# Routed-expert tiles: rows as fp16 halves by a transposing DMA, second product with weights stationary

## The chip, the cores and the metric

One core of one Trainium2 chip. The metric is the device time of the whole program in microseconds (us); the profiler's record of one execution is what the rows are read from. The core's engines run one program each, in order: TensorE (PE; its weight loads are shown as PEld), VectorE (DVE), ScalarE (ACT), GpSimd (POOL) and SyncE (SP, which issues most DMAs). They are coupled by semaphores only, and every wait is written by hand.

## The reference, cut to what matters

64 images of 196 patches and a text of 32 tokens give 64 x 229 = 14,656 tokens of 128 numbers. After the embedding comes a gated attention unit per image, and then a mixture of experts, in which the change lies:

```python
t = layernorm(h).reshape(-1, 128)                       # (T, 128)
hs = gelu(einsum('td,nfd->ntf', t, sw1) + sb1)          # 2 shared experts, F = 512
shared = einsum('ntf,ndf->td', hs, sw2) + sb2.sum(0)
probs = softmax(t @ gate_w.T + gate_b)                  # 8 routed experts
top_v, top_i = top_k(probs, 2)
cw = zeros_like(probs).at[arange(T)[:, None], top_i].add(top_v)
hr = gelu(einsum('td,efd->etf', t, rw1) + rb1)
oe = einsum('etf,edf->etd', hr, rw2) + rb2
out = h + shared + einsum('etd,te->td', oe, cw)
```

## The kernel before, in words

Products of fp32 values are made of fp16 halves: a = a_hi + a_lo, and a x b = a_hi x b_hi + a_lo x b_hi + a_hi x b_lo, three matmuls into one PSUM bank.

*Stages.* (1) `embed_and_attend` handles images in 32 pairs, one pair's period being some 15 to 18 us, with the work of several pairs interleaved. Its end for a pair is the second norm (`second_norm`), which writes the normalised rows as fp32 into `row_bufs`, with the token's number and its weight behind the 128 values (a row is `ROW` = 130 words). TensorE turns these rows into columns for the gate and for the shared experts (`x2_columns`); SyncE stores the rows in DRAM (`store_x2`), and GpSimd scatters each row by an indirect DMA to its slot in `slots_dram`, which is sorted by expert (`scatter_rows`). (2) The shared experts of pairs 0 to 17, and the rows' scatter to the slot of their second choice. (3) The tile stage: 122 tiles of 256 slots, each of one expert. (4) The shared experts of pairs 18 to 31, while the routed results are read back, weighted and added.

*The tile stage.* The loop over tiles is unrolled (`tiles`), and each engine runs its own `step(t)`. SyncE's `load_tile` brings the 256 rows to SBUF, two rows per partition, into one of eight buffers. In step t the engines do:

- TensorE: up products f = 0, 1 of tile t (`up`, three matmuls of 256 columns each, L1831 to L1833), the two fp32 transposes of tile t+2's rows (`transposes`, L1821), up products f = 2, 3, and the second product of tile t-2 (`down`): one matmul that writes the bias into the bank (L1846), then for each of four parts of F and two halves of the rows three matmuls of 128 columns (L1854 to L1856), the hidden values stationary, so that the result comes out as rows.
- ScalarE: four gelu (`gelu`, L1617), which wait for `up_done`; the high half of tile t+2's columns (`columns`, L1600); and the result of tile t-2, scaled by the token's weight, to `y_sb` (`out_y`, two instructions, L1608), which wait for `down_done`.
- VectorE: the hidden values' high half (`split`, L1743), the low half (L1745), the tokens' numbers as integers (`y_rows`, L1734), and the low half of tile t+2's columns (`columns_low`, L1750), which gives `x_ready`, for which the up products of t+2 wait.
- GpSimd: two indirect DMAs of the scaled rows of a tile to `y_dram` (`scatter_y`, L1526), which wait for `y_ready`.

A load of tile t waits until the rows of t-8 have been transposed, their numbers copied, and their result scaled (`x_tr`, `row_set`, `y_ready`). The down product of t waits for `hid_ready` of t and, for its bank, for `y_ready` of t-2.

## Time and profile before

| | us |
|---|---|
| median of 3 runs | 1407.85 |
| lowest and highest of them | 1403.8, 1413.64 |
| the profiled execution | 1415.41 |
| its span | 1413.7 |
| its tile stage (806 to 1272 us) | 466 |

The span is from the first to the last recorded instruction. Busy times are sums of durations on an engine; records on TensorE overlap, as its matmuls are pipelined, and "idle before" is the time an engine stood still ahead of a group of instructions, with what ended it behind an arrow. A wait put down to "remote" is one whose end no engine's just-ended instruction explains.

### The profile page before, as it was taken

How to read it: one execution, taken by the hardware profiler on the slowest of the kernel's cores; microseconds unless marked ns; L12 is line 12 of the kernel's file. 1: busy time of each engine (PE TensorE's matmuls, PEld its weight loads, DVE VectorE, ACT ScalarE, POOL GpSimd, SP SyncE). 2: the span in 40 equal slices, each digit the busy share in tenths (PEclk: the TensorE clock that was granted, in tenths of full speed). 3: DMA queues.
4: the chain of work that ended last, by engine and by line, in shares of the span. 5: the costliest groups of instructions: out<-in, count | busy, mean ns of one | idle time of the engine just before them, and what ended most of it. 6: DMA issues, size and time to landing. Idle time of an engine off the chain costs nothing.

```text
span 1413.7 us, 32736 instructions
## 1 busy us (share of the span) xinstructions
PE 1231.0 (87%) x9758; PEld 918.7 (65%) x9758; DVE 1002.7 (71%) x2606; ACT 812.2 (57%) x1957; POOL 856.1 (61%) x808
## 2 busy tenths in 40 slices
PE   5998898889888888769986988888888888889998
PEld 3776676777767667635543577777777777774555
DVE  5787777777776766579865766655666666668998
ACT  2665555555644545445544466666666566667887
POOL 5346655566566555568876545666665666666654
PEclk9999999999999999989998999999999999999999
DMA  5333433333433321224453222222222222217998
GB/s 162 106 102 116 115 116 116 115 116 116 123 111 113 113 70 58 84 80 105 111 131 102 73 55 73 70 71 74 69 77 67 69 74 71 69 46 140 208 200 173
DMA packets 141691, 143.55 MB, mean 102 GB/s; under 512 B 21436, under 2 KB 120377, under 8 KB 141524
## 3 DMA queue, kind: packets, MB, share of 16 engines
q1 hardware_dynamic: 100500, 93.91, 24.3%
q0 software_dynamic: 36992, 40.97, 12.4%
q10 hardware_dynamic: 4032, 6.57, 1.8%
q8 instruction: 89, 1.46, 0.5%
q14 instruction: 78, 0.64, 0.2%
HBM read 86.37 MB, written 55.96 MB: 101 GB/s over the span
## 4 chain that ended last, share of the span: by engine, by line
PE 36%; issue 27%; POOL 20%; DVE 7%; ACT 5%; another core or an unknown queue 3%; DMA 1%; ACTq 0%; SPq 0%; POOLq 0%; DVEq 0%
POOL slots_dram L481 7%; PE bank L1831 4%; PE bank L1833 4%; PE bank L1832 3%; PE bank L1856 3%; POOL rstd L522 3%; PE bank L1855 2%; PE bank L1854 2%; PE bank L1234 2%; PE bank L1236 2%; PE bank L1235 2%; POOL rstd L528 2%; PE bank L1275 2%; PE bank L1276 2%
## 5 line engine op out<-in xcount | busy, mean ns | idle before, releaser
L1526 POOL DMA_INDIRECT y_dram<-y_sb,y_row x244 | 287.9, 1180 | 189.3 <-ACT y_sb L1608 82.0
L1617 ACT ACTIVATE gel_all<-bank,b 128x256 f32<-128x256 f32 x488 | 196.8, 489 | 90.9 <-remote 44.1
L1242 ACT ACTIVATE gel_all<-bank,b 128x458 f32<-128x458 f32 x256 | 154.6, 640 | 101.1 <-PE bank L1236 49.9
L1743 DVE CAST hid_all<-gel_all 128x1024 f16<-128x1024 f32 x122 | 88.6, 726 | 170.4 <-ACT gel_all L1617 156.3
L1854 PE MATMUL bank<-w_part_hi,hid_all 128*128 x976 | 171.7, 220 | 1.3 <-issue 1.2
L1856 PE MATMUL bank<-w_part_hi,hid_all 128*128 x976 | 170.8, 219 | 1.7 <-issue 1.4
L1855 PE MATMUL bank<-w_part_lo,hid_all 128*128 x976 | 170.7, 219 | 0.5 <-issue 0.3
L1831 PE MATMUL bank<-xT_r,w_part_hi 128*128 128x256 f16 x488 | 134.3, 275 | 40.5 <-DVE xT_r L1750 18.8
L481 POOL DMA_INDIRECT slots_dram<-row_bufs,slot_1st x128 | 130.5, 1020 | 37.6 <-issue 37.6
L1745 DVE TENSOR_TENSOR hid_all<-gel_all,hid_all 128x1024 f16<-128x1024 f32 x122 | 149.5, 1225 | 4.2
L1515 POOL DMA_INDIRECT slots_dram<-row_bufs,slot_2nd x104 | 124.7, 1199 | 36.5 <-issue 31.5
L1253 DVE TENSOR_TENSOR hid_all<-gel_all,hid_all 128x916 f16<-128x916 f32 x128 | 142.4, 1113 | 4.4
L1832 PE MATMUL bank<-xT_r,w_part_hi 128*128 128x256 f16 x488 | 133.8, 274 | 10.9 <-issue 10.9
L1833 PE MATMUL bank<-xT_r,w_part_lo 128*128 128x256 f16 x488 | 133.8, 274 | 7.9 <-issue 7.8
L1251 DVE CAST hid_all<-gel_all 128x916 f16<-128x916 f32 x128 | 89.3, 698 | 52.3 <-ACT gel_all L1242 38.0
L1608 ACT ACTIVATE y_sb<-bank,rows_r 128x128 f32<-128x128 f32 x244 | 78.9, 390 | 81.0 <-remote 65.6
L992 PE MATMUL bank<-xin,tokw 126*128 126x392 f32 (+1 forms) x320 | 115.9, 510 | 9.2 <-DMA tokw<-in_tokw_rest 8.4
L1100 PE MATMUL bank<-kern,v_sb 117*128 117x229 f32 (+1 forms) x512 | 117.6, 375 | 3.1 <-ACT v_sb L889 2.3
L1100 PEld LDWEIGHTS bank<-kern,v_sb 117*128 117x128 f32 (+1 forms) x512 | 99.6, 199 | 23.4 <-issue 11.0
L1535 POOL DMA_DIRECT2D scratch<-y_dram x64 | 79.3, 1932 | 46.6 <-DMA scratch<-y_dram 46.1
L1075 PE MATMUL bank<-xnT,uvw 128*128 128x458 f16 x288 | 74.2, 367 | 35.9 <-ACT v_sb L889 29.6
L1854 PEld LDWEIGHTS bank<-w_part_hi,hid_all 128*128 128x128 f16 x976 | 95.7, 98 | 5.5 <-issue 3.7
(192 smaller groups left out, 3163.3 us busy)
## 6 DMA issues: line engine op xcount, KB each, us to landing
xin<-in_xmain SPq DMA_DIRECT2D x32, 771.8 KB
rows_r<-slots_dram SPq DMA_DIRECT2D x122, 130.0 KB
x2r_dram<-row_bufs SPq DMA_DIRECT2D x32, 260.0 KB
x2t_dram<-x2T SPq DMA_DIRECT2D x32, 229.0 KB
row_bufs<-x2r_dram SPq DMA_DIRECT2D x26, 260.0 KB
x_cols<-x2t_dram ACTq DMA_DIRECT2D x28, 229.0 KB
stage<-in_ffn_w SPq DMA_DIRECT2D x20, 256.0 KB
xin<-in_xrest SPq DMA_DIRECT2D x32, 128.6 KB
```

The costliest lines, as they stand in the source:

```text
L481: pool.indirect_dma_start(out=slots_dram, in_=rows_1st[0:m, buf, c, :], in_offset=None, out_offset=bass.IndirectOffsetOnAxis(ap=slot_1st[0 ...
L1100: last = pe.matmul(av_bank[img][:, e * SEQ:(e + 1) * SEQ], v_sb[0:rows, img, c, e * P:(e + 1) * P], kern[0:rows, img, c, :], start=c == 0, ...
L1242: act.activation(self.gel[:, f // 2 % 2, f % 2, :], self.up_dst(k, f), ACT.Gelu, bias=self.b1[:, f:f + 1]).then_inc(self.gel_ready, 1)
L1526: pool.indirect_dma_start(out=y_dram, in_=y_sb[:, s, c, :], in_offset=None, out_offset=bass.IndirectOffsetOnAxis(ap=y_row[:, s, c:c + 1], ...
L1617: act.activation(gel[:, s8 % 2, f, :], up_bank[s8 % 2][half][:, (f % 2) * TILE:(f % 2 + 1) * TILE], ACT.Gelu, bias=of_expert(b1, SHARED * ...
L1745: dve.tensor_tensor(hid[:, s, 1], gel[:, s8 % 2], hid[:, s, 0], ALU.subtract).then_inc(hid_ready, 1)
L1831: pe.matmul(dst, hi, xT[:, s8 % 4, 0, :], start=True, stop=False)
L1832: pe.matmul(dst, hi, xT[:, s8 % 4, 1, :], start=False, stop=False)
L1833: last = pe.matmul(dst, lo, xT[:, s8 % 4, 0, :], start=False, stop=True)
L1854: pe.matmul(part, h_hi, w2_hi, start=False, stop=False)
L1855: pe.matmul(part, h_hi, w2_lo, start=False, stop=False)
L1856: last = pe.matmul(part, h_lo, w2_hi, start=False, stop=f == NF - 1 and c == TILE_CH - 1)
```

## The change

*Rows.* The second norm writes into a buffer of its own, `x2_rows`; ScalarE writes its fp16 high half (`halves_hi`) and VectorE the low half (`halves_low`) into the place of the 128 fp32 values in `row_bufs`. Stores and scatters wait for `rows_ready`, the transposes of stage 1 read `x2_rows`. Rows in DRAM keep their size.

*Loads.* `load_tile` issues two DMAs: a transposing one, of the 256 halves of each row straight into `xT` (now eight buffers), and one of the two words behind them into `tags`. Tile t's load waits for the up products of t-8 instead of their transposes. `transposes`, `columns` and `columns_low` are gone.

*The second product.* The weights are stationary and the hidden values move, 256 columns, 12 matmuls; the result comes out as columns. ScalarE copies it with the bias as a column added (`copy_y`) into `y_turn`, and in the next step TensorE turns it back to rows (`turn`, two fp32 transposes), from where ScalarE scales it into `y_sb` as before, a step later than before (`out_y` of t-3). The bias matmul is gone, and `b2` is loaded as eight columns. The last tiles' turns and copies stand between the first late pair's products.

```diff
+            for e in range(EXPERTS):
+                sp.dma_start(b2[:, NF * e:NF * e + 1], routed_b2[0:1, HID * e:HID * (e + 1)].rearrange("o d -> d o")).then_inc(b2_loaded, 16)
...
             def store_x2(b, parity, buf):
 
-                sp.wait_ge(x2_ready, b + 1)
+                sp.wait_ge(rows_ready, b + 1)
...
             def scatter_rows(b, g, buf):
                 pool.wait_ge(slots_up, g + 1)
-                pool.wait_ge(x2_ready, b + 1)
+                pool.wait_ge(rows_ready, b + 1)
...
+            def halves_low(b, buf):
+
+                dve.wait_ge(rows_hi, b + 1)
+                dve.tensor_tensor(rows_16[:, buf, :, HID:2 * HID], x2_rows[:, :, :], rows_16[:, buf, :, 0:HID],
+                                  ALU.subtract).then_inc(rows_ready, 1)
...
+                if reaches(b, 1):
+                    act.wait_ge(tr3_done, b)
+                    act.wait_ge(rows_ready, b)
                 for c in range(4):
-                    last = act.activation(rows_1st[:, buf, c, 0:HID], acc[:, bass.ds(4 * b + c, 1), :], ACT.Identity,
+                    last = act.activation(x2_rows[:, c, :], acc[:, bass.ds(4 * b + c, 1), :], ACT.Identity,
...
+            def halves_hi(b, buf):
+
+                act.wait_ge(x2_ready, b + 1)
+                act.activation(rows_16[:, buf, :, 0:HID], x2_rows[:, :, :], ACT.Copy).then_inc(rows_hi, 1)
...
-                to_columns(rows_1st[:, buf, :, 0:HID], tr3_done)
+                to_columns(x2_rows, tr3_done)
...
-                    sp.wait_ge(x_tr, t - TILE_BUFS + 1)
+                    sp.wait_ge(up_done, 2 * (t - TILE_BUFS + 1))
...
-                sp.dma_start(rows[:, b], slots_dram[bass.ds(at, TILE), :].rearrange("(c p) w -> p c w", p=P)
+                sp.dma_start(xT[:, b], slots_16[bass.ds(at, TILE), 0:2 * HID], transpose=True).then_inc(tile_in[b], 16)
+                sp.dma_start(tags[:, b], slots_dram[bass.ds(at, TILE), HID:].rearrange("(c p) w -> p c w", p=P)
...
-            def columns(t, s8):
-                act.wait_ge(x_tr, t + 1)
-                if reaches(t, 4):
-                    act.wait_ge(up_done, 2 * (t - 3))
-                act.activation(xT[:, s8 % 4, 0, :], tr_bank[s8 % 2][:, 0:TILE], ACT.Copy).then_inc(x_hi, 1)
-
             def out_y(t, s8):
 
-                act.wait_ge(down_done, t + 1)
+                act.wait_ge(y_turned, t + 1)
                 if reaches(t, Y_TILES):
                     act.wait_ge(y_out[s8], 2 * TILE_CH * (t - s8))
                 for c in range(TILE_CH):
-                    last = act.activation(y_sb[:, s8, c, :], down_bank[s8 % 2][:, c * HID:(c + 1) * HID], ACT.Copy,
-                                          scale=rows[:, s8, c, HID + 1:HID + 2])
+                    last = act.activation(y_sb[:, s8, c, :], tr_bank[s8 % 2][:, c * HID:(c + 1) * HID], ACT.Copy,
+                                          scale=tags[:, s8, c, 1:2])
                 last.then_inc(y_ready, 1)
+
+            def copy_y(t, s8, n):
+
+                e = experts.of(n, NF)
+                act.wait_ge(down_done, t + 1)
+                if reaches(t, 2):
+                    act.wait_ge(y_turned, t - 1)
+                act.activation(y_turn[:, s8 % 2, :], down_bank[s8 % 2][:, 0:TILE], ACT.Identity,
+                               bias=b2[:, bass.ds(e, 1)]).then_inc(y_col, 1)
...
-                if not (isinstance(t, int) and t + AHEAD >= TILES):
-                    columns(t + AHEAD, (s8 + AHEAD) % 8)
+                if reaches(t, LAG + 1):
+                    out_y(t - LAG - 1, (s8 - LAG - 1) % 8)
                 if reaches(t, LAG):
-                    out_y(t - LAG, (s8 - LAG) % 8)
+                    copy_y(t - LAG, (s8 - LAG) % 8, s8 % 4 - LAG)
...
-            def columns_low(t, s8):
-
-                dve.wait_ge(x_hi, t + 1)
-                dve.tensor_tensor(xT[:, s8 % 4, 1, :], tr_bank[s8 % 2][:, 0:TILE], xT[:, s8 % 4, 0, :],
-                                  ALU.subtract).then_inc(x_ready, 1)
...
-            def transposes(t, s8):
-                pe.wait_ge(tile_in[s8], 2 * (t - s8) + 16)
-                if reaches(t, 2):
-                    pe.wait_ge(x_ready, t - 1)
-                for c in range(TILE_CH):
-                    last = pe.transpose(tr_bank[s8 % 2][:, c * P:(c + 1) * P], rows[:, s8, c, 0:HID], ident[:, :])
-                last.then_inc(x_tr, 1)
-
             def up(t, s8, e, f):
                 if f == 0:
-                    pe.wait_ge(x_ready, t + 1)
+                    pe.wait_ge(tile_in[s8], 4 * (t - s8) + 32)
...
-                    pe.wait_ge(y_ready, t - 1)
+                    pe.wait_ge(y_col, t - 1)
                 else:
                     pe.wait_ge(early.acc_done, EARLY_PAIRS)
-                dst = down_bank[s8 % 2][:, 0:TILE_CH * HID]
-                pe.matmul(dst.rearrange("p (c d) -> p c d", d=HID), ones[:, :],
-                          b2[:, bass.ds(e, HID)].rearrange("p (c d) -> p c d", c=1).to_broadcast([P, TILE_CH, HID]),
-                          start=True, stop=False)
+                dst = down_bank[s8 % 2][:, 0:TILE]
                 for f in range(NF):
                     w2_hi, w2_lo = (w[NF + f][:, bass.ds(e, P)] for w in w_routed)
-                    for c in range(TILE_CH):
-                        part = dst[:, c * HID:(c + 1) * HID]
-                        h_hi, h_lo = hid[:, s, 0, f, c * P:(c + 1) * P], hid[:, s, 1, f, c * P:(c + 1) * P]
-                        pe.matmul(part, h_hi, w2_hi, start=False, stop=False)
-                        pe.matmul(part, h_hi, w2_lo, start=False, stop=False)
-                        last = pe.matmul(part, h_lo, w2_hi, start=False, stop=f == NF - 1 and c == TILE_CH - 1)
+                    pe.matmul(dst, w2_hi, hid[:, s, 0, f, :], start=f == 0, stop=False)
+                    pe.matmul(dst, w2_hi, hid[:, s, 1, f, :], start=False, stop=False)
+                    last = pe.matmul(dst, w2_lo, hid[:, s, 0, f, :], start=False, stop=f == NF - 1)
                 last.then_inc(down_done, 1)
+
+            def turn(t, s8):
+                pe.wait_ge(y_col, t + 1)
+                if reaches(t, 2):
+                    pe.wait_ge(y_ready, t - 1)
+                for c in range(TILE_CH):
+                    last = pe.transpose(tr_bank[s8 % 2][:, c * HID:(c + 1) * HID], y_turn[:, s8 % 2, c * P:(c + 1) * P], ident[:, :])
+                last.then_inc(y_turned, 1)
...
-                if not (isinstance(t, int) and t + AHEAD >= TILES):
-                    transposes(t + AHEAD, (s8 + AHEAD) % 8)
+                if reaches(t, LAG + 1):
+                    turn(t - LAG - 1, (s8 - LAG - 1) % 8)
                 up(t, s8, e, 2)
                 up(t, s8, e, 3)
                 if reaches(t, LAG):
```

## Rows read from the trace of the kernel before

**Rows 1.** Windows by stage: us, busy us and count by engine, clock, DMA share, GB/s.

```profile
40.00:591.00 551.00, 486.00 (x3150) 386.81 (x3149) 409.32 (x1639) 290.06 (x621) 311.89 (x325) 0.98 0.36 105
...
806.00:1272.00 466.00, 402.00 (x4794) 347.87 (x4793) 288.62 (x494) 292.33 (x857) 282.41 (x240) 0.99 0.26 69
1272.00:1414.00 142.00, 136.11 (x739) 72.54 (x737) 124.59 (x158) 109.09 (x254) 84.78 (x69) 1.00 0.92 180
```

**Rows 2.** Groups of instructions in the tile stage, 850 to 1250 us.

```profile
L1526 POOL DMA_INDIRECT y_dram<-y_sb,y_row x212 | 250.1, 1180 | 148.9 <-ACT y_sb L1608 75.7 <-issue 57.3 <-DVE y_row L1734 15.9
L1617 ACT ACTIVATE gel_all<-bank,b 128x256 f32<-128x256 f32 x424 | 170.9, 490 | 75.5 <-remote 38.6 <-PE bank L1833 33.2 <-issue 3.2
```

**Rows 3.** Waits in the tile stage, 850 to 1250 us: total us, times, longest.

```profile
POOL y_dram L1526 <- ACT y_sb L1608: 75.7, 35, 3.5
ACT y_sb L1608 <- remote: 63.9, 35, 3.3
...
ACT gel_all L1617 <- remote: 38.6, 20, 3.4
ACT gel_all L1617 <- PE bank L1833: 33.2, 40, 2.0
...
ACT y_sb L1608 <- PE bank L1856: 9.5, 13, 1.6
```

**Rows 4.** Waits in the last stage, 1272 to 1414 us.

```profile
ACT y_sb L1608 <- remote: 1.3, 1, 1.3
```

**Rows 5.** Timeline of the tile stage, 934.3 to 942.8 us, all engines.

```profile
934.95 0.97 POOL L1526 DMA_INDIRECT y_dram<-y_sb,y_row  x1 [2.05 <-ACT y_sb L1608]
...
935.82 0.38 PE L1821 MATMUL bank<-ident,rows_r 128*128 128x128 f32 x2
...
936.04 0.27 PE L1831 MATMUL bank<-xT_r,w_part_hi 128*128 128x256 f16 x1
...
936.53 0.84 ACT L1617 ACTIVATE gel_all<-bank,b 128x256 f32<-128x256 f32 x2 [0.17 <-issue]
936.59 0.27 PE L1833 MATMUL bank<-xT_r,w_part_lo 128*128 128x256 f16 x1
...
936.80 0.22 PE L1854 MATMUL bank<-w_part_hi,hid_all 128*128 x1
...
938.09 0.22 PE L1856 MATMUL bank<-w_part_hi,hid_all 128*128 x1
...
938.86 0.97 POOL L1526 DMA_INDIRECT y_dram<-y_sb,y_row  x1 [0.30 <-issue]
...
940.77 0.84 ACT L1617 ACTIVATE gel_all<-bank,b 128x256 f32<-128x256 f32 x2 [3.40 <-remote]
```

**Rows 6.** Timeline of ScalarE, 953.3 to 956.2 us, a step without a hold.

```profile
953.64 1.57 ACT L1617 ACTIVATE gel_all<-bank,b 128x256 f32<-128x256 f32 x4
955.07 0.42 ACT L1600 ACTIVATE xT_r<-bank 128x256 f16<-128x256 f32 x1
955.33 0.67 ACT L1608 ACTIVATE y_sb<-bank,rows_r 128x128 f32<-128x128 f32 x2
955.83 0.90 ACT L1617 ACTIVATE gel_all<-bank,b 128x256 f32<-128x256 f32 x2
```

**Rows 7.** Waits in the embed-and-attend stage, 150 to 560 us.

```profile
ACT row_bufs L910 <- DVE shift L717: 49.2, 21, 3.7
ACT v_sb L889 <- PE bank L1081: 44.4, 17, 4.4
```

**Rows 8.** Groups of instructions of the whole span, two 128x512 forms.

```profile
L1302 DVE TENSOR_TENSOR acc<-acc,bank 128x512 f32<-128x512 f32 x31 | 21.1, 680 | 0.6 <-PE bank L1294 0.6
...
L924 ACT ACTIVATE w_part_hi<-stage 128x512 f16<-128x512 f32 x16 | 10.1, 631 | 0.0
```

**Rows 9.** DMA issues of the tile loads: queue, count, KB each.

```profile
rows_r<-slots_dram SPq DMA_DIRECT2D x122, 130.0 KB
```

**Rows 10.** Timeline of SyncE's queue, 796 to 812 us.

```profile
799.38 8.66 SPq L1457 DMA_DIRECT2D rows_r<-slots_dram  x8
```

More of the change, by code:

```diff
@@ L551, in step @@
                     sum_text(j + 2)
-                if isinstance(i, int) and 2 <= i < 2 + B2_STEPS:
-                    sum_biases(i - 2)
+                if i == 2:
+                    sum_biases()
             gather_text(0)
@@ L833, in vector @@
             x2_low(b, 1)
+            halves_low(b, b % ROW_BUFS)
             top(b, 1)
@@ L1653, in scalar @@
                     if k == 0 and f == 3:
+                        copy_y(TILES - 1, (TILES - 1) % 8, (TILES - 1) % 4)
+                        out_y(TILES - 2, (TILES - 2) % 8)
+                    if k == 0 and f == 5:
                         out_y(TILES - 1, (TILES - 1) % 8)
@@ L1729, in y_rows @@
             def y_rows(t, s8):
-                dve.wait_ge(tile_in[s8], 2 * (t - s8) + 16)
+                dve.wait_ge(tile_in[s8], 4 * (t - s8) + 32)
                 if reaches(t, Y_TILES):
                     dve.wait_ge(y_out[s8], 2 * TILE_CH * (t - s8))
-                dve.tensor_copy(y_row[:, s8, :], rows[:, s8, :, HID]).then_inc(row_set, 1)
+                dve.tensor_copy(y_row[:, s8, :], tags[:, s8, :, 0]).then_inc(row_set, 1)
             def split(t, s8):
@@ L1755, in step @@
                 y_rows(t, s8)
-                if not (isinstance(t, int) and t + AHEAD >= TILES):
-                    columns_low(t + AHEAD, (s8 + AHEAD) % 8)
                 if t == 0:
                     early.accumulate(dve, EARLY_PAIRS - 1)
-            for t in range(AHEAD):
-                columns_low(t, t)
             tiles(dve, step)
@@ L1830, in up @@
                 hi, lo = (w[f][:, bass.ds(e, P)] for w in w_routed)
-                pe.matmul(dst, hi, xT[:, s8 % 4, 0, :], start=True, stop=False)
-                pe.matmul(dst, hi, xT[:, s8 % 4, 1, :], start=False, stop=False)
-                last = pe.matmul(dst, lo, xT[:, s8 % 4, 0, :], start=False, stop=True)
+                pe.matmul(dst, hi, xT[:, s8, 0, :], start=True, stop=False)
+                pe.matmul(dst, hi, xT[:, s8, 1, :], start=False, stop=False)
+                last = pe.matmul(dst, lo, xT[:, s8, 0, :], start=False, stop=True)
                 if f % 2 == 1:
@@ L1869, in step @@
                     early.turn(pe, EARLY_PAIRS - 1)
-                if not (isinstance(t, int) and t + AHEAD >= TILES):
-                    transposes(t + AHEAD, (s8 + AHEAD) % 8)
+                if reaches(t, LAG + 1):
+                    turn(t - LAG - 1, (s8 - LAG - 1) % 8)
                 up(t, s8, e, 2)
@@ L1881, in tensor @@
             pe.wait_ge(done.ws_done, WBLOCKS)
-            pe.wait_ge(done.b2_up, B2_STEPS)
             early.down(pe, EARLY_PAIRS - 1, 0)
@@ L1885, in tensor @@
             early.down(pe, EARLY_PAIRS - 1, 1)
-            for t in range(AHEAD):
-                transposes(t, t)
             for j in range(2, NJ):
@@ L1891, in tensor @@
             tiles(pe, step)
+            turn(TILES - 3, (TILES - 3) % 8)
             down(TILES - 2, (TILES - 2) % 8, (TILES - 2) % 4)
```

65 lines of the change are left out of this document (28 added, 37 removed).

## The prediction

> **What bounds the kernel now.** I read the windows by stage first [rows 1]. The reader should look at the TensorE column: 486 of 551 us busy in the embed-and-attend stage, 402 of 466 in the tile stage, 136 of 142 in the last stage. The last is bound by TensorE and the first nearly so. In the tile stage the 466 us are 122 tiles of 3.82 us, and TensorE's 402 looks like a bound, but a record of a matmul holds its pipeline: twelve up matmuls are 0.11 us apart and 24 down matmuls 0.056 apart while each shows 0.22 to 0.27 [rows 5]. What TensorE needs for one tile is 12 x 0.11 = 1.3, 24 x 0.056 = 1.3, two transposes 0.22 from their start to the next matmul's (935.82 to 936.04) and the bias matmul 0.10 (the 0.21 between 936.59 and 936.80 less one up matmul), so 2.96 us. No engine is full: ScalarE has four gelu of 0.49 by the mean, two scaled copies of 0.67 together and a copy of columns of 0.42, but they overlap: in a step that was not held up it is 2.36 us from the first gelu at 953.64 to the end of the last copy at 956.00 [rows 2, 6]; GpSimd has two scatters of 1.18 us with 0.30 between them, 2.96 us [rows 2, 5].
>
> So 3.82 is waits. The groups of waits come next [rows 3]: ScalarE waits for TensorE 145 us in 106 tiles, 1.37 us a tile, and 102.5 of it (0.97 a tile) is put down to "remote", that is, to no engine that had just ended. The timeline shows what that is [rows 5]. TensorE's second pair of up products ends at 936.86; the gelu that waits for it starts at 940.77, 3.9 us later, after 3.40 us of "remote", and in between GpSimd runs four scatters in a row (934.95 to 939.83). The last one's end and the wait's end are 0.9 us apart. There are 55 such waits of ScalarE in 106 tiles, up to 3.4 us long, and none of the waits for ScalarE or VectorE is put down so [rows 3]. In the last stage, nearly without scatters, such a wait is one of 1.3 us [rows 4]. I take it that **TensorE's semaphore updates are held while GpSimd issues scatters**. That is an inference from coincidence in time, not shown by a run.
>
> **The change, part by part.** The sum is made against the profiled execution, 1415.4 us, which is 7.6 us above the median of the three runs.
>
> Removed from the tile loop: the bias matmul (0.10 us TensorE), ScalarE's 0.42 us copy of columns [rows 6] and VectorE's subtraction behind it, and the wait of the next tiles' up products for those. The two transposes stay in number (of the result instead of the rows, 0.38 us for the pair in the trace, 0.22 from its start to the next up product at 936.04 [rows 5]). The second product is 12 matmuls of 256 columns for 24 of 128: 12 x 0.11 = 1.32 against 24 x 0.056 = 1.34, nothing. Added on ScalarE: one 128x256 copy with a bias column, by the 0.42 of the removed copy [rows 6] and the 0.49 of a gelu with bias [rows 2]; I take 0.48, the form with the bias. ScalarE's own work hence goes from 2.36 to about 2.45, TensorE's from 2.96 to 2.86, GpSimd's stays 2.96. None of these is the 3.82, so the busy times decide nothing; the order of waits does.
>
> *The order.* Before, ScalarE's copy of tile t's result is two steps behind its up products, and TensorE transposes rows two tiles ahead, so TensorE could be some two steps ahead of ScalarE and part of a late update was covered. After, TensorE in step t stops in front of the turn of t-3 until ScalarE has copied down product t-3 (its last work of step t-1); behind the turn are queued up products f2 and f3 of t and the down product of t-2. ScalarE's second gelu of t waits for f2 and f3, its scaled copies for the turn, its biased copy for the down product, and the next turn waits for that copy. This is a loop of one step: semaphore 0.10, turn 0.22, f2 and f3 6 x 0.11 = 0.66, the last one's pipeline 0.16, semaphore 0.10, and then ScalarE's chain: two gelu 0.72 (four take 1.43 from start to start [rows 6]), two scaled copies 0.57 (0.50 from start to start in that step, 0.83 where issue comes between [rows 5, 6]; I take a value near the lower), the biased copy to its end 0.48. That is 3.01 us; the two semaphores of 0.10 are an estimate, below the 0.17 of issue ahead of a gelu [rows 5]; at nothing the loop is 2.81. TensorE's own 2.86 with two stops and GpSimd's 2.96 are as long. So without any late update the step would be 3.0.
>
> *The late updates.* Each on this loop now delays everything, since no second step lies between. Price: between none, 3.01, and all that ScalarE waits for TensorE today, 3.01 + 1.37 = 4.38. I take today's "remote" part, 0.97 [rows 3], as the scatters stay the same in number and length: 3.98 a tile, against 3.82. The term is 122 x (3.98 - 3.82) = **+19 us**, its ends 122 x (3.01 - 3.82) = -99 and 122 x (4.38 - 3.82) = +68.
>
> *The loads.* A tile's load becomes a transposing DMA of 128 KB of halves and one of 8-byte tags. Today a load is 130 KB [rows 9], issued up to eight tiles ahead; it now may start when the result of t-8 is copied out, at step t-5, some 15 to 19 us ahead of its use. The stage moves 69 GB/s at a DMA share of 0.26 [rows 1], so a plain 128 KB takes about 0.49 us of all engines, and a step of 3.8 us bears eight times that. SyncE's second issue, 0.4 to 1.1 us more by the eight loads in 8.66 us [rows 10], stays far under the step. No row shows a transposing DMA: its cost lies between 0 (hidden) and the rival below. I take 0, as the nearest row has eight times its time.
>
> *The attend stage.* Each of 32 pairs gets a copy to fp16 on ScalarE, 128x512, as L924's 0.63, and a subtraction on VectorE, as L1302's 0.68 [rows 8]; the stores and scatters of rows wait for them. ScalarE has waits in this stage that cover its part (44.4 us for v, 49.2 for the shift, in 410 us [rows 7]), VectorE is busy 409 of 551 [rows 1], and TensorE, which sets the pace, waits for neither, as its columns still come from the unsplit rows. The two new waits of the second norm are on events of the pair before. But both engines are in order, and what stands behind the new work (the top choice on VectorE, scaled rows on ScalarE) starts later by it. Ends: 0 and 32 x (0.63 + 0.68) = +42; I take 0.2 us a pair, **+6 us**, nearer to the covered end as both engines have idle time in each pair of 17.2 us. If that cover is gone, it is the +42.
>
> *The rest.* Eight column DMAs of the bias and four GpSimd operations less, at the start, beside the loads of weights: 0. The last turns stand between the late pair's products, and the last scaled copy behind two more gelu: 0 to 3, I take **+2**.
>
> Sum: 19 + 6 + 2 = +27, that is 1442 for a profiled execution, and less the 7.6 **1435** as a median.
>
> **The rivals.** *A, faster: the late updates shrink.* If GpSimd's scatters come in twos, with idle time between, instead of fours [rows 5], each run holds fewer updates: the first scatter of a run delays nearly none, the third and fourth nearly all. The lockstep makes ScalarE hand out one tile at a time, so this could come. At a quarter of today's lateness the step is 3.01 + 0.24 = 3.25, the stage gets 122 x 0.57 = 70 shorter, with +8 for the rest: 1407.9 - 62 = **1346**. For it: GpSimd waits for ScalarE's copies today in 35 places only, 75.7 us for 212 scatters [rows 2, 3], and does several after each. Against it: two tiles of scatters are 5.9 us, and if it ever falls two tiles behind, fours come back. It decides where a tile's copies come out evenly.
>
> *B, no change.* The late updates cost 0.74 a tile, and the loop, which without them is 0.8 shorter than today's step, gives most of that back: 3.75, -8 for the stage, +8 for the rest: **1408**. That is the forecast with a quarter less lateness.
>
> *C, much slower: the transposing DMA becomes the bound.* From 3.8 us a tile on it sets the step, whatever else is done. At 6 us, twelve times a plain load, 122 x 2.2 = +266: **1674**. For it: the element is two bytes, and no row shows such a transfer. Against it: the factor needed is eight. The Trainium skill, "DMA: Bandwidth & Descriptors", section "Latency and other measured facts", states 261 GB/s for a transposing DMA of pieces that do not lie together, by which this one would take about 0.5 us (an estimate); by that the step would be what the loop makes it. No row here shows it.
>
> **How the numbers follow.** Forecast (slower, own range 1420 to 1478) 0.40; A 0.30; B 0.20; C 0.10. The price of lateness runs from -99 to +68, so the range goes from A's 1345 up to 1480, where the +68 with 6 and 2 ends (1407.9 + 76 = 1484); outside are C and the far end of A. A measurement of this kernel tells about 1% from no change (its three runs span 0.7%). Faster by over 1%: A and a sliver of B, 0.31; within 1%: the rest of B, 0.19; slower: the forecast and C, 0.50.
>
> **What would show it.** In the changed trace the step's period is about 3.98 us; ScalarE's waits on "remote" or TensorE, over 106 tiles, are 100 us or more, at the scaled and biased copies and the second gelu; TensorE waits at the turn for ScalarE's biased copy. GpSimd still runs scatters in fours: if in twos with gaps, A. The up products should not wait for a DMA; if they do, in every tile, C. The pair's period in the attend stage should be within 0.4 us of before, and no step should wait for the halves. I would be wrong if the late updates are not tied to scatters, if the loop has slack that I did not see (the turn could overlap with the up products queued ahead of it), or if a transposing DMA also slows the scatters beside it.

## The result and the profile after

The changed kernel takes 1421.45 us in the median of 26 runs against 1410.68 of the kernel before, a ratio of 1.0057 with an interval of 1.0033 to 1.0081, which is 8 us; the medians are 10.8 apart, because the ratio leaves out runs more than 1.5% above the fastest of the same kernel, four of the 26 and the profiled execution. The forecast was 27. That profiled execution of the changed kernel took 1430.86 us, so a second one of 1424.33 stands beside it below. The chips that the runs fell on are of two kinds: on two of them the kernel before has medians of 1409 and 1411 us (called A here, as the recorded result is by its 1410.68), on two others 1438 us (B). On B the two kernels gave 1.0129 (1.0069 to 1.0189; four runs of the changed one), 18 us.

One mark cuts the time into terms: the first gelu of a tile on ScalarE. A second, the subtraction of the columns of the 30th pair, stands for the embed-and-attend stage alone. "One tile" is the mean step from tile 8 to tile 117. From the timelines, in us (the execution of the kernel before on B, 1426.74, is 11 below its median there, so the difference of the two B rows is some 7 too large):

| execution | 30th pair | first gelu of a tile | first to last gelu | one tile | after it |
|---|---|---|---|---|---|
| before, A | 584.3 | 810.8 | 455.1 | 3.77 | 145.1 |
| changed, A, profiled | 567.8 | 793.8 | 487.0 | 4.07 | 145.6 |
| changed, A, again | 570.7 | 797.0 | 476.3 | 4.00 | 146.5 |
| before, B | 590.7 | 811.2 | 465.0 | 3.87 | 146.0 |
| changed, B | 582.5 | 802.8 | 497.3 | 4.13 | 147.5 |

So two terms work against each other. The tile stage is 21 to 32 us longer on A and 32 on B, where the forecast had 19. The embed-and-attend stage, with its added work, is 14 to 17 us *shorter* on A and 8 on B, where the forecast had 6 longer. One execution of the kernel before is a thin base for that: two others on A whose program is the same up to the tile stage (experiment 6) start it at 802.4 us both, with the 30th pair at 580.7 and 581.4. Against those the start is 5 to 9 us earlier, and the 30th pair 10 to 14. The rest is 0.5 to 1.5 us longer, forecast 2.

The windows of the changed kernel, columns as in [rows 1]:

```profile
40.00:591.00 551.00, 486.04 (x3209) 387.78 (x3207) 430.56 (x1702) 309.41 (x661) 315.35 (x330) 0.98 0.37 107
...
806.00:1272.00 466.00, 378.48 (x2973) 298.09 (x2971) 231.59 (x344) 296.45 (x800) 282.98 (x230) 0.94 0.31 66
```

In the first stage VectorE and ScalarE are busy 20 us more each, as costed, and TensorE is not: it has got through more of its program by 591 us. In the tile stage TensorE is busy 378 us for 402, at a granted clock of 0.94 for 0.99; in one step of it, 1007.4 to 1010.6 us, the granted clock was 0.50, which is the lower level of 1.2 GHz, and matmuls were 0.21 us apart for 0.11 at the full 2.4 GHz; TensorE had waited 1.9 us at the turn just before.

Groups of the tile stage, 850 to 1250 us, which answer to [rows 2]:

```profile
L1534 POOL DMA_INDIRECT y_dram<-y_sb,y_row x198 | 244.3, 1234 | 156.5 <-ACT y_sb L1610 94.0 <-issue 62.5
L1628 ACT ACTIVATE gel_all<-bank,b 128x256 f32<-128x256 f32 x395 | 164.8, 475 | 91.1 <-PE bank L1828 68.1 <-remote 14.2 <-issue 5.0
...
L1620 ACT ACTIVATE y_turn<-bank,b 128x256 f32<-128x256 f32 x98 | 47.1, 480 | 53.6 <-remote 29.2 <-PE bank L1845 22.5
L1853 PE MATMUL bank<-ident,y_turn 128*128 128x128 f32 x198 | 44.0, 305 | 73.7 <-ACT y_turn L1620 58.3 <-issue 11.9
```

The biased copy (L1620) takes 0.48 us, as forecast. Scatters are a little longer (1.23 for 1.18 us). The waits of the same stretch, which answer to [rows 3]:

```profile
POOL y_dram L1534 <- ACT y_sb L1610: 94.0, 37, 4.0
...
ACT gel_all L1628 <- PE bank L1828: 68.1, 93, 2.9
...
PE bank L1853 <- ACT y_turn L1620: 58.3, 38, 3.7
ACT y_turn L1620 <- remote: 29.2, 12, 3.7
ACT y_turn L1620 <- PE bank L1845: 22.5, 27, 1.5
...
ACT gel_all L1628 <- remote: 14.2, 12, 3.1
```

ScalarE's waits for TensorE, 68.1 + 14.2 + 29.2 + 22.5 = 134 us in 98 tiles, are 1.37 us a tile, what they were before. New is the PE row: TensorE stands at the turn (L1853) for the biased copy, which the forecast named. No wait of the up products for a load is in the list. On SyncE's queue a load is now two issues:

```profile
1000.59 1.21 SPq L1464 DMA_TRANSPOSE xT_r<-slots_dram  x1
1002.00 0.42 SPq L1465 DMA_DIRECT2D tags_r<-slots_dram  x1
```

That is 1.63 us of issue for a step of 4. Rival C is out: the load is hidden. The Trainium skill ("DMA: Bandwidth & Descriptors", section "Latency and other measured facts") states 261 GB/s for a transposing DMA of pieces that do not lie together, about 0.5 us for this load (an estimate). The trace agrees as far as that the load is hidden; no run here measured its bandwidth.

ScalarE in a stretch with a hold, columns as in [rows 6]:

```profile
999.78 0.63 ACT L1610 ACTIVATE y_sb<-bank,tags_r 128x128 f32<-128x128 f32 x2
1001.63 0.47 ACT L1620 ACTIVATE y_turn<-bank,b 128x256 f32<-128x256 f32 x1 [1.22 <-PE bank L1845]
1004.61 1.57 ACT L1628 ACTIVATE gel_all<-bank,b 128x256 f32<-128x256 f32 x4 [2.51 <-PE bank L1828]
...
1009.00 0.84 ACT L1628 ACTIVATE gel_all<-bank,b 128x256 f32<-128x256 f32 x2 [1.21 <-PE bank L1828]
```

The reader should see two things: the biased copy of 1001.63 waits 1.22 us for the down product, and then the next gelu waits 2.51 us for up products that TensorE had ended at 1000.88, ahead of that wait. Nothing of another step fills either.

### The profile page after: what moved, and what is told of

It is laid out like the page before. It is cut to its first block, busy times and chain, and to the rows that moved or that the text cites. A ratio compares the mean times of both kernels' runs of the same rounds, so it can differ in the third digit from the quotient of the medians.

```text
span 1429.1 us, 29902 instructions
## 1 busy us (share of the span) xinstructions
PE 1233.1 (86%) x8172; PEld 888.7 (62%) x8172; DVE 977.8 (68%) x2516; ACT 854.7 (60%) x1989; POOL 866.2 (61%) x803
## 4 chain that ended last, share of the span: by engine, by line
PE 41%; issue 24%; POOL 20%; ACT 8%; another core or an unknown queue 3%; DVE 2%; ACTq 1%; DMA 0%; POOLq 0%; SPq 0%; DVEq 0%
POOL slots_dram L476 7%; PE bank L1828 4%; PE bank L1242 3%; PE bank L1240 3%; PE bank L1241 3%; PE bank L1281 3%; PE bank L1282 3%; PE bank L1283 3%; PE bank L1853 3%; POOL rstd L506 3%; PE bank L1845 3%; PE bank L1826 3%; PE bank L1843 3%; PE bank L1827 3%
## 5 line engine op out<-in xcount | busy, mean ns | idle before, releaser
L1534 POOL DMA_INDIRECT y_dram<-y_sb,y_row x244 | 301.5, 1236 | 209.3 <-ACT y_sb L1610 135.1
L1628 ACT ACTIVATE gel_all<-bank,b 128x256 f32<-128x256 f32 x488 | 202.9, 475 | 111.9 <-PE bank L1828 82.1
L1843 PE MATMUL bank<-hid_all,w_part_hi 128*128 128x256 f16 x488 | 141.4, 290 | 1.2 <-DVE acc L1308 1.2
L1844 PE MATMUL bank<-hid_all,w_part_hi 128*128 128x256 f16 x488 | 141.2, 289 | 0.0
L1845 PE MATMUL bank<-hid_all,w_part_lo 128*128 128x256 f16 x488 | 141.0, 289 | 0.0
L1826 PE MATMUL bank<-xT_r,w_part_hi 128*128 128x256 f16 x488 | 137.6, 282 | 3.8 <-issue 1.9
L1828 PE MATMUL bank<-xT_r,w_part_lo 128*128 128x256 f16 x488 | 137.5, 282 | 0.1
L1827 PE MATMUL bank<-xT_r,w_part_hi 128*128 128x256 f16 x488 | 137.5, 282 | 0.0
L1853 PE MATMUL bank<-ident,y_turn 128*128 128x128 f32 x244 | 53.6, 302 | 85.7 <-ACT y_turn L1620 68.7
L998 PE MATMUL bank<-xin,tokw 126*128 126x392 f32 (+1 forms) x320 | 112.7, 499 | 8.4 <-DMA tokw<-in_tokw_rest 7.6
L1106 PEld LDWEIGHTS bank<-kern,v_sb 117*128 117x128 f32 (+1 forms) x512 | 98.0, 196 | 22.5 <-issue 10.5
L1240 PE MATMUL bank<-x_cols,w_shared_hi 128*128 128x458 f16 x256 | 92.7, 362 | 6.4 <-ACT gel_all L1248 4.0
L1853 PEld LDWEIGHTS bank<-ident,y_turn 128*128 128x128 f32 x244 | 25.9, 143 | 115.7 <-ACT y_turn L1620 90.4
```

The source lines that it names most:

```text
L1106: last = pe.matmul(av_bank[img][:, e * SEQ:(e + 1) * SEQ], v_sb[0:rows, img, c, e * P:(e + 1) * P], kern[0:rows, img, c, :], start=c == 0, ...
L1534: pool.indirect_dma_start(out=y_dram, in_=y_sb[:, s, c, :], in_offset=None, out_offset=bass.IndirectOffsetOnAxis(ap=y_row[:, s, c:c + 1], ...
L1628: act.activation(gel[:, s8 % 2, f, :], up_bank[s8 % 2][half][:, (f % 2) * TILE:(f % 2 + 1) * TILE], ACT.Gelu, bias=of_expert(b1, SHARED * ...
L1826: pe.matmul(dst, hi, xT[:, s8, 0, :], start=True, stop=False)
L1827: pe.matmul(dst, hi, xT[:, s8, 1, :], start=False, stop=False)
L1828: last = pe.matmul(dst, lo, xT[:, s8, 0, :], start=False, stop=True)
```

## The experiments

*Held updates.* Where a number of "held" updates is given, it is the count of TensorE's semaphore events between 860 and 1200 us that came over 0.15 us behind the end of the matmul that makes them, out of all in that stretch.

**1. No scatters.** Theory and rival: TensorE's updates are late because of GpSimd's scatters of results, or for another reason. In both kernels GpSimd's scatters are taken out, and SyncE writes a tile's rows to consecutive places (the permutation is left out):

```diff
-            for t in range(TILES):
-                scatter_y(t)
...
+            def store_y(t):
+                sp.wait_ge(y_ready, t + 1)
+                sp.dma_start(y_dram[t * TILE:(t + 1) * TILE, :].rearrange("(c p) d -> p c d", p=P), y_sb[:, t % Y_TILES]).then_inc(y_out[t % Y_TILES], 16)
```

> The changed kernel without GpSimd's scatters of results: SyncE writes each tile's rows to consecutive places, so the permutation of the rows is left out. If TensorE's updates are late because of the scatters, no wait is put down to remote in the tile stage and the step is the loop's 3.0 us (1300 us in all); if they are late for another reason, it stays at 3.9 to 4.1.

> The kernel before without GpSimd's scatters of results, in the same way (the permutation of the rows is left out). If the scatters make the updates late: 2.96 to 3.1 us a tile, about 1325 us; if not, 3.77.

Measured on B, where the kernel before takes 1438.74: 1347.83 and 1330.98 us, one execution each. A tile takes 3.22 us in the changed kernel, where I expected 3.0 and 1300 us in all, and 3.01 in the one before. Of 421 and 446 updates none is held (97 of 299 and 179 of 347 with scatters, on A). The waits of the kernel before without scatters, and then of the changed one:

```profile
ACT gel_all L1610 <- PE bank L1826: 33.8, 111, 0.5
ACT y_sb L1601 <- PE bank L1849: 27.0, 108, 0.8
```

```profile
ACT gel_all L1621 <- PE bank L1821: 49.0, 110, 2.0
PEld bank L1846 <- ACT y_turn L1613: 28.5, 75, 1.1
```

No row says "remote" any more. So the scatters hold the updates: this was argued in the prediction and is shown now; SyncE still writes the same bytes to `y_dram`, so it is not that traffic by itself. The experiment also gives the price of the scatters, GpSimd's own time included: 0.76 (A) and 0.86 (B) us a tile in the kernel before, 0.78 to 0.85 and 0.91 in the changed one (the runs without scatters are on B alone). The rest of the difference, 3.22 - 3.01 = 0.21 us a tile, is there with no held update at all; from first to last gelu it is 389.0 - 367.1 = 22 us. A part of it belongs to this test and not to the loop, as SyncE now has three DMAs to issue per tile in the changed kernel. It waits 6.8 us in 340, and some up products wait for a load:

```profile
PE bank L1819 <- DMA tags_r<-slots_dram: 6.5, 8, 1.6
```

The first of these waits is at 996 us. In tiles 8 to 56, up to 984 us, a tile takes 3.17 us, behind that 3.26. So the loop's own price is 0.16 us a tile, 20 us a stage, and with it the scatters' price in the changed kernel is 0.83 to 0.96. ScalarE in the changed kernel without scatters shows the loop of one step:

```profile
1002.73 0.47 ACT L1613 ACTIVATE y_turn<-bank,b 128x256 f32<-128x256 f32 x1
...
1004.48 0.84 ACT L1621 ACTIVATE gel_all<-bank,b 128x256 f32<-128x256 f32 x2 [0.20 <-PE bank L1821]
1005.21 0.62 ACT L1603 ACTIVATE y_sb<-bank,tags_r 128x128 f32<-128x128 f32 x2
1005.79 0.47 ACT L1613 ACTIVATE y_turn<-bank,b 128x256 f32<-128x256 f32 x1
```

From the end of one biased copy (1003.20) it is 1.28 us to the second gelu, past turn and up products, 0.73 to the scaled copies, 0.58 to the biased copy and 0.47 to its end: 3.06 us for a forecast of 3.01.

**2. The loop of one step taken apart.** In the changed kernel the turn is moved behind the down product, and the scaled copy a step later:

```diff
-                if reaches(t, LAG + 1):
-                    turn(t - LAG - 1, (s8 - LAG - 1) % 8)
                 up(t, s8, e, 2)
                 up(t, s8, e, 3)
                 if reaches(t, LAG):
                     down(t - LAG, (s8 - LAG) % 8, s - LAG)
+                if reaches(t, LAG + 1):
+                    turn(t - LAG - 1, (s8 - LAG - 1) % 8)
...
-                    out_y(t - LAG - 1, (s8 - LAG - 1) % 8)
+                    out_y(t - LAG - 2, (s8 - LAG - 2) % 8)
```

> The changed kernel with the turn moved behind the down product and the scaled copy one step later, so that neither the up products nor the down product are queued behind ScalarE's biased copy. Theory A (the loop of one step): 3.4 to 3.8 us a tile, 1375 to 1405 us. Rival (GpSimd's scatters, or the loads, set the step): 4.0 and no change from the changed kernel.

> The changed kernel with rounds on the same chip as the two partial ones. Theory: its gain in the embed-and-attend stage hangs on one update of TensorE that falls into the 0.3 us between two gathers, so it is 14 to 17 us where that update gets out during the third gather, and 0 to 5 us where it gets out only after it; the whole kernel is then 0.6% slower, or 1.0 to 1.9% slower. Rival: the gain is firm, and the ratio is 1.005 on any chip.

> The kernel before once more, for the stages on this chip beside the next three: tile stage from 811 us at 3.77 us a tile, logits updated 8.1 us after the subtraction of the columns in the pairs with three gathers of text, if chips do not differ; if this chip holds updates longer, all of these are later.

> The turn behind the down product, again, on the same chip: 3.8 to 3.95 us a tile; if the loop of one step is what the changed kernel lost, it is faster than the changed kernel by 0.05 to 0.15 us a tile, 6 to 18 us.

All on B: ratios 0.9968 (0.9935 to 1.0002) and 0.9966 (0.9936 to 0.9996), beside 1.0129 of the changed kernel. A tile takes 3.92 and 3.90 us for 4.13: not the 3.4 to 3.8 that I first expected, but 0.22 us a tile, 27 us a stage, less than with the loop, and more than the 0.05 to 0.15 expected for the second run. The waits of the second of these runs:

```profile
ACT y_turn L1620 <- remote: 57.7, 29, 3.0
...
PE bank L1854 <- ACT y_turn L1620: 27.5, 44, 2.1
```

TensorE's wait at the turn is 27.5 us, less than half of the 65.2 that it is in the changed kernel on this chip. But 225 of 341 updates are held, and the step stays a little above the 3.87 of the kernel before: the scatters' price is left. The granted clock is a rival for the 0.22: from 850 to 1250 us it is 0.98 here and 0.93 in the changed kernel on this chip. The 0.05 of 400 us are 20 us, 0.21 a tile, if TensorE were on the path all the time (an estimate, and the most that it can be). So this experiment does not separate the loop's length from the clock that is lower with it; the first does, as the clock is 1.00 in both of its kernels.

**3. Loads alone.** The halves, the transposing loads and nothing of the new second product (bias matmul, `down` and `out_y` as before):

```diff
+                sp.dma_start(xT[:, b], slots_16[bass.ds(at, TILE), 0:2 * HID], transpose=True).then_inc(tile_in[b], 16)
+                sp.dma_start(tags[:, b], slots_dram[bass.ds(at, TILE), HID:].rearrange("(c p) w -> p c w", p=P)
+                             ).then_inc(tile_in[b], 16)
...
-                if not (isinstance(t, int) and t + AHEAD >= TILES):
-                    transposes(t + AHEAD, (s8 + AHEAD) % 8)
```

> The halves and the transposing loads alone, with the second product of the kernel before (hidden values stationary, bias matmul, result copied out two steps behind). Theory A: the longer tile step comes from the loop of one step through the turn; without it the step has 2.96 us of TensorE and GpSimd and the late updates that it had: 3.4 to 3.77 us a tile, and with the earlier start of the stage 1350 to 1390 us. Rival B: the transposing loads themselves make the step longer; then 4.0 us a tile and 1410 to 1425.

> Halves and transposing loads alone, again, on the same chip as the changed kernel: 3.8 to 3.95 us a tile and a ratio of 0.99 to 1.0, below the changed kernel's by the price of the new second product, 0.5 to 1.5%.

On B: 0.9963 (0.9931 to 0.9995) and 0.999 (0.9957 to 1.0023), 3.92 and 3.84 us a tile. ScalarE has an eighth less to do (218 us busy for 248 from 850 to 1250 us) and the step gains nothing against 3.87. Held updates are now 2.3 to 2.5 us late in the mean (1.55 to 1.75 before), and the granted clock in that stretch is 0.94 for 1.00; no run here separates what each of the two takes. The hoped-for 3.4 was wrong, and the loads are not what makes the step of the changed kernel longer.

**4. The halves alone.** The kernel before with the two instructions per pair into a buffer that nobody reads, with the changed kernel's waits; then each alone:

```diff
+                act.activation(half_sb[:, :, 0:HID], rows_1st[:, buf, :, 0:HID], ACT.Copy).then_inc(rows_hi, 1)
...
+                dve.tensor_tensor(half_sb[:, :, HID:2 * HID], rows_1st[:, buf, :, 0:HID], half_sb[:, :, 0:HID],
+                                  ALU.subtract).then_inc(rows_ready, 1)
```

> The kernel before, with the changed kernel's two instructions per pair added (the high half on ScalarE, the low half on VectorE, the same places in the programs and the same waits of the store and the scatter), but into a buffer that nobody reads; rows, loads and tiles stay. Theory 1: the 17 us by which the tile stage starts earlier in the changed kernel come from these two instructions, which move other work away from late updates of TensorE; the first gelu of a tile is then at about 794 us instead of 811, and the whole kernel some 15 us faster. Theory 2: they come from the bias operations that GpSimd no longer does at the start; then the first gelu is at 811 to 817.

> As the one before it, with ScalarE's copy alone. If VectorE's subtraction ahead of the top choice makes the gain: first gelu of a tile at 811 to 817 us. If ScalarE's copy makes it: about 794.

> VectorE's subtraction alone, on fp32 rows, in the same place ahead of the top choice. If it makes the gain: first gelu of a tile at about 794 us, and VectorE's wait for the logits put down to remote falls from 41 us to about 14. If ScalarE's copy makes it: 811 to 817.

> The changed kernel once more, for the spread of its stages: the tile stage starts at 794 us and takes 4.07 us a tile if the profiled execution is typical; if its 1431 us came from a slow tile stage, 1420 us with about 3.98 us a tile.

> The kernel before with the two instructions of the halves into an unread buffer, once more. If the update of the logits gets out during the third gather (7.4 to 7.5 us after the subtraction of the columns), first gelu of a tile at 793 to 797 us; if only after it (8.2 to 8.3 us), at 805 to 813.

On A: both together 0.9933 (0.9905 to 0.9961), faster with more work; ScalarE's alone 1.0026 (1.0005 to 1.0047), VectorE's alone 1.0025 (0.9995 to 1.0054). The 30th pair is at 571.2 and 573.1 us with both, 587.8 and 583.3 with one, 584.3 with none. So theory 1 holds, as the bias operations are still there, but neither instruction does it by itself. In the second execution with both, the first gelu is at 799.8 us, between the two values that I had expected. What both do together is seen in the pairs with three gathers of text. First the kernel before, then the changed one (both A), then the changed one on B; each from GpSimd's second gather to VectorE's addition to the logits (L724, L714), with the last of TensorE's logits products (L1042, L1048):

```profile
344.98 1.01 POOL L451 DMA_INDIRECT emb<-in_emb,hash_now  x1 [0.83 <-POOL hash_now L446]
...
345.66 0.19 PE L1042 MATMUL bank<-gate,x2T 128*112 128x8 f16 x1
...
346.29 0.96 POOL L451 DMA_INDIRECT emb<-in_emb,hash_now  x1 [0.30 <-issue]
347.81 0.19 DVE L724 TENSOR_TENSOR lgs<-bank,gateb 128x32 f32<-128x32 f32 x1 [3.39 <-remote]
```

```profile
334.40 0.68 DVE L605 TENSOR_TENSOR row_bufs<-x_rows,row_bufs 128x512 f16<-128x512 f32 x1
334.68 1.29 POOL L446 DMA_INDIRECT emb<-in_emb,hash_now  x1 [0.82 <-issue]
...
335.87 0.19 PE L1048 MATMUL bank<-gate,x2T 128*112 128x8 f16 x1
...
336.27 0.96 POOL L446 DMA_INDIRECT emb<-in_emb,hash_now  x1 [0.30 <-issue]
336.82 0.19 DVE L714 TENSOR_TENSOR lgs<-bank,gateb 128x32 f32<-128x32 f32 x1 [1.74 <-PE bank L1048]
```

```profile
342.96 1.29 POOL L446 DMA_INDIRECT emb<-in_emb,hash_now  x1 [0.82 <-issue]
...
344.15 0.19 PE L1048 MATMUL bank<-gate,x2T 128*112 128x8 f16 x1
...
344.55 0.96 POOL L446 DMA_INDIRECT emb<-in_emb,hash_now  x1 [0.31 <-issue]
345.94 0.19 DVE L714 TENSOR_TENSOR lgs<-bank,gateb 128x32 f32<-128x32 f32 x1 [2.58 <-remote]
```

In the kernel before the last product ends at 345.85, inside the second gather (to 345.99), and the update reaches VectorE at 347.8, past the third gather's end. In the changed one the product ends half a microsecond later against the gathers, and VectorE's subtraction (L605) lies beside the second gather, which takes 1.29 us for 1.01: the product ends at 336.06, between two gathers (335.97 and 336.27), and VectorE starts at 336.82, inside the third. The two runs with one instruction tell which does which. With ScalarE's copy alone, the product is late by that half microsecond (it ends 6.72 us behind the start of the columns' subtraction, for 6.20 before), the second gather is not longer, and the product falls into the third:

```profile
344.45 0.62 ACT L919 ACTIVATE half_sb<-row_bufs 128x512 f16<-128x512 f32 x1
...
348.06 1.01 POOL L453 DMA_INDIRECT emb<-in_emb,hash_now  x1 [0.83 <-issue]
...
349.26 0.19 PE L1053 MATMUL bank<-gate,x2T 128*112 128x8 f16 x1
...
349.37 0.96 POOL L453 DMA_INDIRECT emb<-in_emb,hash_now  x1 [0.30 <-issue]
350.87 0.19 DVE L726 TENSOR_TENSOR lgs<-bank,gateb 128x32 f32<-128x32 f32 x1 [3.00 <-PE bank L1053]
```

With VectorE's alone the product ends at the 6.20 of before, inside the second gather. The subtraction, which does not stand behind a copy there, starts 0.37 us earlier and ends as the gather starts, and the gather takes 1.00. Both wait as before. So ScalarE's copy delays the product, VectorE's subtraction moves the gap, and only together do they meet. On B the same timing to 0.02 us ends at 345.94, past the third gather. VectorE's waits for the logits in 150 to 560 us, before and after on A:

```profile
DVE lgs L724 <- remote: 41.5, 12, 4.6
...
DVE lgs L724 <- PE bank L1042: 12.8, 7, 2.6
```

```profile
DVE lgs L714 <- PE bank L1048: 19.1, 14, 2.4
...
DVE lgs L714 <- remote: 14.4, 6, 3.4
```

The "remote" part falls from 41.5 to 14.4 us. Both rows together are 54.3 us in 22.6 pairs of 18.17 us before, 2.40 a pair, and 33.5 in 23.3 pairs of 17.60 after, 1.44: 0.96 less wait. VectorE's busy time (the third busy figure) in the same stretch, before and after, closes the account:

```profile
150.00:560.00 410.00, 357.22 (x2314) 282.88 (x2313) 303.21 (x1239) 213.58 (x457) 240.74 (x252) 0.98 0.36 105
150.00:560.00 410.00, 362.95 (x2396) 289.32 (x2396) 325.31 (x1299) 232.57 (x498) 248.11 (x258) 0.99 0.37 109
```

A pair has 0.5 us more work on VectorE and 1.1 us less idle time, which makes the 0.57 by which it is shorter, and 0.96 of the 1.1 are the logits' waits. The wait from product to VectorE in the pairs with three gathers is 1.8 us before and 0.7 to 1.0 with both instructions on A, 2.4 and 1.5 to 1.8 on B. I have no run that shows what differs between the chips. On B the halves were not run without other changes, and kernels with both instructions start the tile stage at 801 to 815 us there, for 811 and 815 without: the 8 us that the changed kernel shows on B, where I expected 0 to 5, are within that spread.

**5. Gathers moved.** Is it the gathers that hold the logits' update? In the kernel before, without halves:

```diff
-                if text_ahead:
-                    gather_text(j + 3)
                 if last_ahead:
                     gather_last(j + 2)
...
                     front_powers(i + 3, 1 - p)
+                if text_ahead:
+                    gather_text(j + 3)
```

> The kernel before with one thing moved: in every second pair GpSimd gathers the text's rows behind its two norm steps and not right behind the scatter of rows. Theory: in those pairs TensorE's update of the logits is held by the gathers, and VectorE stands still for it, 1.8 to 2.5 us; with the gathers moved the wait falls below 1 us in them, with no halves anywhere, and the tile stage starts earlier than at 811 us unless the gathers hold something as costly in the new place. Rival: the update is held by something else (the scatter before, or TensorE's queue), and the wait stays at 1.8 to 2.5.

```profile
DVE lgs L724 <- PE bank L1042: 26.7, 18, 1.9
...
DVE lgs L724 <- remote: 7.5, 3, 2.7
```

On A: 1.0081 (1.0052 to 1.0111), slower, but as a test it is plain. In the pairs whose gathers moved the wait falls from 1.8 to 0.13 us and the pair from 19.2 to 16.3 us; the pairs that now get the gathers take 21.0 for 17.1. So this update is held by the gathers. In their new place another one is late more often: ScalarE's "remote" wait for the product that makes v (L889) is 31.9 us for 14.0 before. That this alone makes the longer pairs is not shown, as the granted clock in 150 to 560 us is also lower, 0.93 for 0.98.

**6. A pause between scatters.** If updates get out in gaps, more work on GpSimd should make the tile faster:

```diff
+            pool.wait_ge(fill_out, 16 * (EXPERTS + 1))
             for t in range(TILES):
                 scatter_y(t)
+                for m in range(1):
+                    pool.wait_ge(filled, 2 + 1 * t + m)
+                    pool.memset(fill[:, :, 0:HID], 0.0).then_inc(filled, 1)
```

> The kernel before with one memset of 128x256 on GpSimd behind the two scatters of each tile, which does nothing but keep the next scatter back for 0.2 to 0.4 us. Theory: updates that are held get out in a gap between scatters if it is long enough; with a pause per tile fewer are held, and the step is shorter than 3.77 to 3.87 us, 3.5 to 3.7, although GpSimd has more to do. Rival: GpSimd is the bound, and each pause adds to the step: 4.0 to 4.2.

> The same with two memsets, 0.5 to 0.8 us of pause per tile. Theory: nearly no update is held and the step is GpSimd's 2.96 and the pause, 3.5 to 3.7 us. Rival: 4.3 to 4.6.

On A: one memset 0.9953 (0.9924 to 0.9983), 3.71 us a tile for 3.77; two 1.0032 (1.0008 to 1.0056), though a tile then takes 3.66. GpSimd's rows with one memset, and with two:

```profile
L1526 POOL DMA_INDIRECT y_dram<-y_sb,y_row x218 | 260.6, 1195 | 105.6 <-ACT y_sb L1612 51.7 <-issue 46.2 <-DVE y_row L1738 7.6
...
L1546 POOL MEMSET fill<- 128x256 f32 x108 | 38.6, 357 | 0.0
```

```profile
L1526 POOL DMA_INDIRECT y_dram<-y_sb,y_row x212 | 230.8, 1089 | 83.9 <-issue 81.7 <-DVE y_row L1738 2.2
...
L1546 POOL MEMSET fill<- 128x256 f32 x212 | 81.2, 383 | 6.1
```

With one memset 168 of 350 updates are held, 1.57 us late in the mean, for 179 of 347 and 1.55 before: hardly fewer, so that the small gain comes from updates getting out is not shown. With two, 173 of 315 are held, not "nearly none", but 0.8 us late in the mean, and GpSimd waits for ScalarE's copies nowhere: it has become the bound, its last scatter ends 32 us behind the last gelu (13 before), and what follows the last gelu takes 162.8 us for 145.1. GpSimd as the sole bound (the rival's 4.0 to 4.6 us) is out, yet the gain is smaller than I expected.

**7. Together.** The unread halves with one memset, and the second experiment's kernel with one memset:

> The kernel before with the two unread instructions of the halves and with one memset per tile on GpSimd. If the two effects are what they were alone (ratios 0.993 and 0.995) and lie in different stages, they add: 0.988, 15 to 18 us below the kernel before; on a chip that holds the logits' update longer, 0.992 to 0.996.

> The changed kernel with the turn behind the down product and one memset per tile on GpSimd. Its updates are held most often of all (225 of 341, 2.1 us in the mean), so a pause should help it more than the kernel before: 3.6 to 3.8 us a tile instead of 3.9, and 1385 to 1400 us where the kernel before takes 1410 (ratio 0.980 to 0.993). If GpSimd's own time is the bound there, 4.0 and 1.005.

On B: 0.9946 (0.9918 to 0.9975) and 0.9924 (0.9887 to 0.996). The first lies where the expectation had it for such a chip. The second is the lowest ratio of a kernel on the changed side, below both kernels (the changed one has 1.0129 there), but its interval overlaps that of the same kernel without the memset (0.9966), and its step is 3.90 us as there: the pause did not do what I expected. Fewer updates are held, 121 of 314 for 225 of 341, but they are 2.96 us late in the mean for 2.07, and the granted clock from 850 to 1250 us is 0.89. Most of the gain shows ahead of the tile stage, which starts at 801.0 us. That start varies by some 14 us between executions of like code on B (801 to 815), so this ratio is measured and its cause is not settled.

## Why the prediction was wrong, step by step

- **The attend stage (+6) failed, and in sign.** The step said that added work is covered or costs, from nothing to +42. The work was as listed, 0.68 us on VectorE and 0.62 on ScalarE per pair. But the prediction, which had found updates held under scatters in the tile stage, did not carry that to a stage with the same kind of DMA and a 41.5 us "remote" wait for the logits. The runs showed that the added work moves an update into a gap between two gathers: by itself, in the kernel before, it gives 0.9933 on A, -9.5 us where the step had +6, and the changed kernel's stage is 5 to 17 us shorter on A, by the execution that it is set against. The range "below nothing" was left out without a reason from a row. Why it gives less on B stays open.
- **The tile term (+19) was near in size, but its parts were not.** It is 21 to 32 us by single executions; by the runs on A, 8 + 9.5 = 17.5 us are left for it and the rest. By its own figures the prediction had the unheld step at 3.01 for the changed kernel and 2.96 (TensorE's and GpSimd's work) for the one before, so nearly the same, and the held part growing as the loop uncovers it, from 0.86 to 0.97. Measured: unheld 3.01 before and 3.17 to 3.22 after, the scatters 0.76 to 0.86 and 0.78 to 0.96. The loop costs 0.16 to 0.21 by itself, and the scatters cost hardly more without the two steps of lead; the lower clock, which the prediction did not have, lies in that second figure. The sum 3.98 came near 4.00 to 4.13 with its first part too low and its second at the top of what was measured: luck.
- **The held updates** were rightly tied to GpSimd's scatters (experiment 1), and the second product, the loads and the copies cost what was listed; the turn takes 0.27 us to the next matmul (1003.26 to 1003.53 in the run without scatters) for 0.22.
- **The rest (+2)** came out at 0.5 to 1.5.
- **The total.** The median of 1421 lies at the low edge of the forecast's own range, for a reason that the range did not hold: the attend term had the wrong sign.
- **Rivals.** A (shorter by 62) came in one half: fewer updates are held in the changed kernel, 97 of 299 for 179 of 347, but the step did not get shorter. B (no change, the late updates shrunk by a quarter) is nearest in ratio, 1.000 for 1.0057, yet not by its mechanism: the tile stage grew and the stage ahead of it shrank. C is out.

## What to carry to other kernels

Where all engines of a stage have slack, as here, look at when updates arrive: count the waits that no engine explains, find what runs beside them, and take that out in one run before costing edits of the work. Such a run may get a bound of its own, as SyncE became here, so read its waits too. Work added to an engine that waits can shorten the program by moving an update past a blocking DMA, so the lower end of such a cost is below nothing, and may hang on tenths of a microsecond and on the chip. A step order that makes one engine wait for the last result of another in every step can cost by itself, 0.16 us a tile here, even where no update is late; read the granted clock beside it, which was 0.93 to 0.94 in the changed kernel from 850 to 1250 us for 1.00 before.

## What the runs showed of the hardware

TensorE's semaphore updates are held while GpSimd issues indirect DMAs, up to 3.9 us [rows 5] when they follow one another at 0.3 us (179 of 347 held with scatters, 0 of 446 without); ScalarE's and VectorE's are not (none of 459 and 235 from 850 to 1250 us in the changed kernel). The scatters cost the kernel before 93 us of its 455 us tile stage, 122 x 0.76; on B the stage goes from 465.0 to 367.1 us without them. Chips differ in when the update comes out: with the same timing of instructions 0.76 us behind the product's end on A and 1.60 on B. A VectorE subtraction from fp32 to fp16 beside a gather made the gather 0.3 us longer, 1.29 for 1.01 us; where it ended as the gather began, the gather took 1.00. A transposing load of 256 rows of 512 bytes takes 1.21 us of SyncE's queue to issue, for 0.42 of the small load behind it.
